# The transpose of a running block inverse: a second product beside each level's own in place of a turn, and other turns as 64x64 products, in an audio tower on eight cores

## What was changed

- `turn`, before one 128x128 transpose per chunk into one bank, becomes four products of 64x64 with `eye64` per chunk into two banks. It serves `turn_x1`, `turn_inverse_norms`, `x_first`, `hat`, `head_norm` and `turn_xn`.
- `level_t` is a product of the masked Y with XT, beside `level_z`, and waits for what `level_z` waits for. The last level now has `level_t` alone. The halves of partitions on which Y and XT lie alternate with the level (`seat_of`), and so do the banks (`y_pair`, `t_pair`).
- `project_g` is four 64x64 products where it was two of 64x128. `head_sum` is two instructions where it was one. The filling products of `keep_warm` (on a tile of zeros) are gone.
- The hats are turned ahead of the levels for quad 0, and the lists of all engines are in a new order.

```diff
             def turn(q, k, src, done):
                 for c in range(NCH):
-                    last = nc.tensor.transpose(bank(q, k)[:, c * P:(c + 1) * P], src[:, c * P:(c + 1) * P], eye[:])
+                    for a, b in CROSS:
+                        last = mm(bank(q, k + a)[dup[b], c * HALF:(c + 1) * HALF], src[dup[a], chunk_b(c, b)], eye64[dup[a]],
+                                  start=True, stop=True)
                 last.then_inc(S[q][done], 1)
...
+        def seat_of(lvl, a, b):
+            return a ^ (b if lvl % 2 else 0)
+        def y_pair(lvl):
+            return 2 * (lvl % 2)
+        def t_pair(lvl):
+            return y_pair(lvl) if lvl < LEVELS - 1 else 2
...
             def level_t(q, lvl):
-                pe.wait_ge(S[q]["z_ready"], 2 * lvl + 1)
-                turn(q, 2, Q[q].X.rearrange("p c a t -> p (c a t)"), "z_done")
+                t = Q[q]
+                pe.wait_ge(S[q]["y_ready"], nth(q, "y_ready", lvl + 1))
+                if lvl == 0:
+                    pe.wait_ge(S[q]["x_first_ready"], nth(q, "x_first_ready"))
+                else:
+                    pe.wait_ge(S[q]["z_ready"], 2 * lvl)
+                for c in range(NCH):
+                    for a, b in CROSS:
+                        at = dup[seat_of(lvl, a, b)]
+                        last = mm(bank(q, t_pair(lvl) + b)[dup[seat_of(lvl + 1, a, b)], c * HALF:(c + 1) * HALF], t.Y[at, c, b, :],
+                                  t.XT[at, c, b, :], start=True, stop=True)
+                last.then_inc(S[q]["z_done"], 1)
...
-                for a in range(2):
-                    mm(filled(bank(q, 1 + a)), w_g1[dup[a]], filled(Q[q].xm[dup[a], M_G, :]), start=True, stop=True).then_inc(S[q]["g1_proj"], 1)
+                for a, h in CROSS:
+                    last = mm(filled(bank(q, 1 + a)[dup[h], :]), w_g1[dup[a], h * HALF:(h + 1) * HALF], filled(Q[q].xm[dup[a], M_G, :]), start=True, stop=True)
+                    if a != h:
+                        last.then_inc(S[q]["g1_proj"], 1)
...
-                stt(Q[q].ogT, bank(q, 2), v(GN_W), Q[q].bv[:], ALU.mult, ALU.add).then_inc(S[q]["og_part"], 1)
+                for b in range(2):
+                    stt(fm(Q[q].ogT)[:, :, b, :], features_of(q, 2)[:, :, b, :], v(GN_W), fm(Q[q].bv[:])[:, :, b, :], ALU.mult, ALU.add).then_inc(
+                        S[q]["og_part"], 1)
...
             turn_x1(0)
-            keep_warm(1, 1, FILL)
             centre_h(1)
             project_early(0)
-            keep_warm(1, 1, FILL)
             project_late(0)
             project_r(0)
-            keep_warm(1, 1, FILL)
+            turn_x1(1)
             norms(0)
-            turn_x1(1)
...
             level_y(0, 1)
-            level_t(0, 0)
-            hat(0, 0)
             project_vb(1)
             level_z(0, 1)
+            level_t(0, 1)
```

More of the change, by code:

```diff
@@ L394, in chunk_b @@
                 return slice(c * P + b * HALF, c * P + b * HALF + HALF)
[L396 to L400, removed]
             def late_weights(q):
@@ L522, in turn_inverse_norms @@
                 pe.wait_ge(S[q]["kk_bc"], nth(q, "kk_bc"))
-                turn(q, 1, Q[q].inv_b, "kk_turned")
+                turn(q, 0, Q[q].inv_b, "kk_turned")
             def project_g2(q):
@@ L577, in hat @@
             def hat(q, k):
-                pe.wait_ge(S[q]["z_ready"], 2 * k + 1)
-                ready = ("bt_ready", "kt_ready")[k]
+                ready = ("kt_ready", "bt_ready")[k]
                 pe.wait_ge(S[q][ready], nth(q, ready))
-                turn(q, 3, (Q[q].bt, Q[q].kt)[k], "hats_turned")
+                if k == 0:
+                    pe.wait_ge(S[q]["g2_act"], nth(q, "g2_act"))
+                    pe.wait_ge(S[q]["bv_ready"], nth(q, "bv_ready"))
+                else:
+                    pe.wait_ge(S[q]["hats_ready"], 1)
+                turn(q, 2, (Q[q].kt, Q[q].bt)[k], "hats_turned")
             def level_y(q, lvl):
@@ L594, in level_y @@
                     for a, b in CROSS:
-                        last = mm(bank(q, b)[dup[a], c * HALF:(c + 1) * HALF], t.NA[dup[b], a, c, 0, :], inverse[dup[b], c, a, :],
+                        last = mm(bank(q, y_pair(lvl) + b)[dup[seat_of(lvl, a, b)], c * HALF:(c + 1) * HALF], t.NA[dup[b], a, c, 0, :], inverse[dup[b], c, a, :],
                                   start=True, stop=True)
@@ L605, in level_z @@
                     pe.wait_ge(S[q]["z_ready"], 2 * lvl)
-                    pe.wait_ge(S[q]["hats_ready"], nth(q, "hats_ready", min(lvl, 2)))
                 pe.wait_ge(S[q]["y_ready"], nth(q, "y_ready", lvl + 1))
                 for c in range(NCH):
[L609 to L617, removed]
+                    for a, b in CROSS:
+                        at = dup[seat_of(lvl, a, b)]
+                        last = mm(bank(q, 2 - y_pair(lvl) + a)[dup[b], c * HALF:(c + 1) * HALF], t.XT[at, c, b, :], t.Y[at, c, b, :],
+                                  start=True, stop=True)
                 last.then_inc(S[q]["z_done"], 1)
             def level_t(q, lvl):
-                pe.wait_ge(S[q]["z_ready"], 2 * lvl + 1)
-                turn(q, 2, Q[q].X.rearrange("p c a t -> p (c a t)"), "z_done")
+                t = Q[q]
+                pe.wait_ge(S[q]["y_ready"], nth(q, "y_ready", lvl + 1))
+                if lvl == 0:
+                    pe.wait_ge(S[q]["x_first_ready"], nth(q, "x_first_ready"))
+                else:
+                    pe.wait_ge(S[q]["z_ready"], 2 * lvl)
+                for c in range(NCH):
+                    for a, b in CROSS:
+                        at = dup[seat_of(lvl, a, b)]
+                        last = mm(bank(q, t_pair(lvl) + b)[dup[seat_of(lvl + 1, a, b)], c * HALF:(c + 1) * HALF], t.Y[at, c, b, :],
+                                  t.XT[at, c, b, :], start=True, stop=True)
+                last.then_inc(S[q]["z_done"], 1)
             def value(q, c, a, b):
@@ L628, in values_in @@
                 for a, b in CROSS:
-                    last = mm(bank(q, b)[dup[a], 0:D], Q[q].NA[dup[b], a, c, 1, :], value(q, c, a, b), start=True, stop=stop,
+                    last = mm(bank(q, b)[dup[a ^ b], 0:D], Q[q].NA[dup[b], a, c, 1, :], value(q, c, a, b), start=True, stop=stop,
                               skip_group_check=True)
@@ L640, in chunk_r @@
                 pe.wait_ge(S[q]["st_ready"], nth(q, "st_ready", 2 * c - 1))
[L641 to L644, removed]
+                for a, b in CROSS:
+                    last = mm(bank(q, b)[dup[a ^ b], 0:D], t.ar[dup[a], 0, chunk_b(c, b)], t.state[dup[a], b, :], start=False, stop=True,
+                              skip_group_check=True)
                 last.then_inc(S[q]["r_done"], 1)
@@ L657, in chunk_sa @@
                 for a, b in CROSS:
-                    last = mm(bank(q, 2 + a)[dup[b], SA:SA + D], t.XT[dup[a], c, b, :], t.r_sb[dup[a], b, :], start=(c == 0), stop=True,
+                    last = mm(bank(q, 2 + (a ^ b))[dup[b], SA:SA + D], t.XT[dup[a ^ b], c, b, :], t.r_sb[dup[a ^ b], b, :], start=(c == 0), stop=True,
                               skip_group_check=True)
@@ L670, in chunk_state @@
                 for a, b in CROSS:
-                    last = mm(bank(q, b)[dup[a], 2 * D:3 * D], t.bh_tm[dup[b], c * P + a * D:c * P + a * D + D], t.sa[dup[b], a, :],
+                    last = mm(bank(q, b)[dup[a], 2 * D:3 * D], t.bh_tm[dup[b], c * P + a * D:c * P + a * D + D], t.sa[dup[b], a ^ b, :],
                               start=False, stop=True, skip_group_check=True)
@@ L683, in chunk_o @@
                     for b in range(2):
-                        last = mm(bank(q, 2 + a)[dup[b], c * D:(c + 1) * D], t.RR[dup[b], a, c, 0, :], t.sa[dup[b], a, :],
+                        last = mm(bank(q, 2 + a)[dup[b], c * D:(c + 1) * D], t.RR[dup[b], a, c, 0, :], t.sa[dup[b], a ^ b, :],
                                   start=False, stop=True, skip_group_check=True)
@@ L704, in turn_xn @@
                 pe.wait_ge(S[q]["norm_done"], NORMS["ln2"])
-                turn(q, 1, Q[q].cent, "xn_turned")
+                turn(q, 0, Q[q].cent, "xn_turned")
             def router(q):
@@ L784, in _ @@
             conv(0, 2, range(3, 5))
+            conv(0, 1, range(0, 2))
             conv(0, 0, range(0, 2))
             conv(0, 0, range(2, 4))
-            conv(0, 1, range(0, 2))
             conv(0, 1, range(2, 4))
             conv(1, 2, range(0, 3))
+            late_weights(0)
+            centre_h(0)
             conv(1, 0, range(0, 2))
-            centre_h(0)
-            late_weights(0)
-            conv(1, 0, range(2, 4))
             conv(1, 2, range(3, 5))
             conv(1, 1, range(0, 2))
+            conv(1, 0, range(2, 4))
             conv(1, 1, range(2, 4))
             turn_x1(0)
-            keep_warm(1, 1, FILL)
             centre_h(1)
             project_early(0)
-            keep_warm(1, 1, FILL)
             project_late(0)
             project_r(0)
-            keep_warm(1, 1, FILL)
+            turn_x1(1)
             norms(0)
```

(186 more changed lines are left out.)

58 lines of the change are left out of this document (25 added, 33 removed).

## The computation

```python
h = _L0_tok_ref(x, ...)          # convolution of 8 taps, 128 -> 64 features, relu: 64 sequences x 248 tokens x 64
h = h + attn(_layernorm(h))      # a delta-rule recurrence over the tokens of each sequence
h = h + ffn(_layernorm(h))       # 8 experts (64 -> 128 -> 64, gelu), the top 2 of each token weighed by a softmax
# inside attn, per sequence and token t:
b_t = kk_t * a_t
sa = jnp.einsum('bvk,bk->bv', S, -kk_t)
S = S * dec_t[:, None, :] + sa[:, :, None] * b_t[:, None, :] + v_t[:, :, None] * k_t[:, None, :]
o_t = jnp.einsum('bvk,bk->bv', S, r_t)
```

## The kernel as it stood

| | |
|---|---|
| time, median of 3 runs | 137.83 us (137.54 to 138.16) |
| span of the profiled execution, slowest core | 137.0 us (the cores: 134.3 to 137.0) |
| TensorE (PE) busy | 118.1 us, 86%, 2774 instructions |
| VectorE (DVE) busy | 73.6 us, 54% |
| ScalarE (ACT) busy | 67.1 us, 49% |
| GpSimd (POOL) busy | 39.1 us, 29% |
| chain that ended last, by engine | PE 74%, DVE 9%, ACT 7%, DMA 4%, issue 2%, POOL 1% |
| granted TensorE clock | tenth 9 in all 40 slices |

### Its profile

How to read it: one execution, slowest core, us unless ns; L and a number is a source line. 1 busy time by engine, 2 the same in 40 slices (tenths; PEclk the granted TensorE clock), 3 DMA queues, 4 the chain that set the end, 5 groups by cost and what they waited for, 6 DMA issues and landing times.

```text
span 137.0 us, 6089 instructions; the slowest of 8 cores (134.3 to 137.0 us)
## 1 busy us (share of the span) xinstructions
PE 118.1 (86%) x2774; PEld 80.8 (59%) x2774; DVE 73.6 (54%) x155; ACT 67.1 (49%) x128; POOL 39.1 (29%) x68
## 2 busy tenths in 40 slices
PE   0099998999998999899898797869899999999980
PEld 0066675353365558688787576743656357795660
DVE  0350124969989887852423565575854853461450
ACT  4100254698965585345434351368357766435600
POOL 8103040525453410000000404003078000798330
PEclk9999999999999999999999999999999999999999
DMA  3770000500022000000000000000000000000004
GB/s 106 177 269 7 0 5 0 170 5 0 0 65 100 2 7 5 0 5 5 5 5 5 5 5 0 5 5 0 5 0 5 0 0 7 5 5 0 5 5 153
DMA packets 2090, 3.94 MB, mean 29 GB/s; under 512 B 144, under 2 KB 1168, under 8 KB 2064
## 3 DMA queue, kind: packets, MB, share of 16 engines
q1 hardware_dynamic: 2064, 3.55, 8.3%
HBM read 3.02 MB, written 0.52 MB: 26 GB/s over the span
## 4 chain that ended last, share of the span: by engine, by line
PE 74%; DVE 9%; ACT 7%; DMA 4%; issue 2%; POOL 1%; SPq 0%; DVEq 0%; ACTq 0%
PE psum L748 11%; PE psum L430 10%; PE psum L735 10%; PE psum L387 8%; PE psum L595 4%; DMA late<-in_x 4%; PE psum L611 3%; PE psum L462 3%; PE psum L558 2%; PE psum L439 2%; PE psum L776 2%; PE psum L762 1%; PE psum L671 1%; PE psum L472 1%; PE psum L658 1%
## 5 line engine op out<-in xcount | busy, mean ns | idle before, releaser
L332 POOL TENSOR_TENSOR st<-st,minus_half 128x8 f32<-128x8 f32 x6 | 10.3, 1712 | 54.6 <-DVE st L1245 54.6
L349 POOL TENSOR_TENSOR kT<-kT,early 128x512 f32<-128x512 f32 x12 | 15.1, 1275 | 18.2 <-DVE early L1425 17.9
L1101 ACT ACTIVATE early<-psum,rest 128x512 f32<-128x512 f32 x24 | 15.3, 690 | 3.8 <-PE psum L735 3.8
L735 PE MATMUL psum<-staged_hats,w_up 64*64 64x512 f32 x128 | 16.8, 605 | 0.1
L1425 DVE TENSOR_TENSOR early<-psum,conv_sum_gate 128x512 f32<-128x512 f32 x14 | 9.7, 690 | 10.9 <-PE psum L748 9.6
L748 PEld LDWEIGHTS psum<-rest,early 128*64 128x64 f32 x384 | 12.1, 138 | 5.7 <-issue 4.0
L748 PE MATMUL psum<-rest,early 128*64 128x64 f32 x384 | 13.3, 224 | 0.2 <-DVE kT L1425 0.2
L430 PE MATMUL psum<-late,w_step 128*64 128x248 f32 x32 | 5.6, 498 | 6.6 <-DMA late<-in_x 6.6
L1339 DVE TENSOR_TENSOR gate_rows<-psum,rest 128x512 f32<-128x512 f32 x10 | 6.9, 690 | 3.6 <-PE psum L595 3.6
L1076 ACT COPY aT_XT<-psum 128x512 f32<-128x512 f32 x8 | 4.7, 587 | 6.8 <-PE psum L387 6.8
L430 PEld LDWEIGHTS psum<-late,w_step 128*64 128x64 f32 x32 | 3.1, 179 | 7.9 <-issue 6.6
(11 more groups left out here) (210 smaller groups left out, 271.0 us busy)
## 6 DMA issues: line engine op xcount, KB each, us to landing
front<-in_front SPq DMA_DIRECT2D x1, 577.5 KB, 8.0
rest<-in_rest SPq DMA_DIRECT2D x1, 568.0 KB, 3.4
late<-in_x SPq DMA_DIRECT2D x2, 256.0 KB, 5.8
late<-in_x SPq DMA_DIRECT2D x1, 512.0 KB, 7.0
w_up<-in_up SPq DMA_DIRECT2D x1, 512.0 KB, 3.5
out<-sq_y SPq DMA_DIRECT2D x2, 256.0 KB, 3.0
first<-in_first SPq DMA_DIRECT2D x1, 268.0 KB, 3.6
```

The lines of the kernel that those rows point to most:

```text
L332: nc.gpsimd.tensor_tensor(Q[q].st[:, 1, :], Q[q].st[:, 0, :], minus_half[:], ALU.pow).then_inc(S[q]["norm_rstd"], 1)
L349: nc.gpsimd.tensor_tensor(t.acc[:], t.acc[:], t.product[:, e % 2, :], ALU.add).then_inc(S[q]["added"], 1)
L735: last = mm(bank(q, k)[dup[b], :], w_up[dup[a], e, b * HALF:(b + 1) * HALF], Q[q].xnT[dup[a], :], start=True, stop=True)
L1101: activation(Q[q].hid[e % HID_SLOTS][a], bank(q, UP_BANKS[n % len(UP_BANKS)]), ACT.Gelu, bias=b_up[:, e:e + 1]).then_inc(S[q]["act_done"], 1)
```

## A guess before measuring

It took TensorE's busy time and waits as the bound: 2.4 (turns) + 0.9 (levels) + 0.4 (filling products) - 0.1 (split head sum, busier VectorE) = 3.6 us, so 137.8 - 3.6 = 134.2 us, range 132.3 to 136.6 us.

## On the chip

Change in run time: +9.0%.

The kernel after takes 150.58 us (median of 4 runs, 150.22 to 155.17), before 137.91 us on the same chip: a ratio of 1.0904, with a 95% interval of 1.0843 to 1.0966. It is 9% slower, where 134.2 us were forecast. In the run of 155.17 us four cores were granted 0.84 to 0.93 of the clock on the mean; the two undisturbed runs took 150.32 and 150.84 us.

What follows compares the result with a forecast made beforehand.

Steps and rivals of the forecast that it cites:

- What bounds the kernel: Whole kernel: TensorE sets the time, busy for 118.1 of 137.0 us and 74% of the chain that ended last.
- The turns: The 22 turns: staying on array quarters and slightly shorter turns free 3.8 us of TensorE's queue, counted as 2.4 us.
- The levels: In the levels: computing the transpose beside the product lets both copies start one product apart, for 0.9 us.
- The filling products: Of three removed, two give nothing back; the third, ahead of the key norms, gives 0.4 us.
- a clock that stays full: Whole kernel: the granted clock was expected to stay full, with gaps of about a microsecond.
- The other side: Hats ahead of quad 0's scores and the new order open 4 us of queue waits: 138.6 us; slower had 0.08.

## Afterwards

### Why the prediction was wrong

It said 134.2 us, 3.6 us faster, and the kernel took 150.58 us, 12.7 us slower than before. The main cause is that TensorE ran out of instructions in the recurrence. A turn was 8 instructions (4 transposes and 4 weight loads). What replaced it, a turn of small products or a level's second product, is 64: 16 products in float32, each of which the trace has as two products and two weight loads. For the 22 turns that makes 22 x 56 = 1232 of the 1236 instructions that were added. The instructions come in blocks of 256, and from 53 to 81 us of the trace after seven blocks took 28.0 us, 4.0 us a block, while the array is through a block of small products in about 1.9 us, by an estimate from 64 of them in 0.47 us. At the ends of blocks it stood still, often in the middle of a group and for up to 1.8 us, in waits for which the profile shows no other engine and no transfer and which it names issue: 11.0 us in all.

The runs bear it out. With everything of the change kept, and its 14 turns outside the levels alone made of 16 instructions each, by transposes over half the array, the kernel took 143.4 us, 7.1 less. With the transposes of levels 0 to 3 also made again by such turns it took 142.9 us, and with four small products per chunk put back into all 22 turns of that kernel 149.9 us. These four hold the array for only 1.5 us more in all than the transposes (22 x 0.07 us). With two products of 64x128 per chunk in their place, which hold the array for 12.5 us more in all but are 704 instructions fewer, it took 151.2 us, 1.3 us more, and no wait named issue was left. Why a block took 4.0 us to come, no run shows.

Point by point:

- *What bounds the kernel.* The prediction took the busy time of TensorE, 118.1 of 137.0 us, for its limit and counted the microseconds that leave its queue. This is the step that failed. It put the number of instructions at nothing, which the page has in the same line (x2774 before, x3392 after). The busy time did not change, 117.8 us, and the time rose by 12.7. Before, that limit was hardly reached: between 65 and 70 us TensorE took 203 products and 195 weight loads, and had one wait named issue, of 0.24 us:

```profile
65.00:70.00 5.00, 4.58 (x203) 4.00 (x195) 1.87 (x6) 1.70 (x4) 0.00 (x0) 1.00 0.02 3
```

```profile
68.48 0.33 PE L684 MATMUL psum<-sa,late 64*64 64x64 f32 x4 [0.24 <-issue]
```

- *The turns, 2.4 us to be gained* by staying on quarters of the array and by a slightly shorter turn. The sizes were nearly right: a product followed by a turn of small products holds 0.51 us (49.83 to 50.34) and the turn 0.47 us, where 0.62 and 0.50 stood before and 0.46 for each was expected. The gain never reached the total, since in the recurrence the supply of instructions was the limit, and a turn cost eight times as many of them.
- *The levels, 0.9 us to be gained* by computing each transpose beside its product. The wait that this was to remove is gone: no product with the masked Y waits for the transpose any more, where 1.4 us were waited before. But on the same products 1.3 us of waits for VectorE's mask came in its place, and TensorE waits 1.6 us, where it did not before, for the copy of the last level's transpose, which now stands right ahead of its first use in the chunks. The new dependence as such is worth little: the kernel whose levels 0 to 3 are turned, with four products per turn, took 149.9 us, the kernel after 150.6, which is no clear difference.
- *The filling products, 0.4 us to be gained, and a clock that stays full.* What they gave back was not tried apart; the front as a whole grew by 3.1 us. That the clock survives without them in the front was right: no core shows less than the full clock ahead of the levels. That it stays full throughout was not: five of the eight cores lost clock in the recurrence (means of 0.974 to 0.988); core 1 was granted 0.94 from 55 to 60 us and 0.72 from 60 to 65 us, while TensorE was busy for 3.36 and 4.08 of each 5 us. It isn't the cause of the result, since the slowest core had a mean of 1.000. The kernel before, with 4.3 to 5.1 us of TensorE's waits in the recurrence, kept the full clock there on all cores; each of the six others, with 6.7 us or more, lost some of it on some cores.
- *The other side.* The danger was seen in the transposes of the hats, which now stand ahead of the scores, and in the new order, for 138.6 us. Some of it is there: with the instruction count almost that of before (5728) and the orders of after, the levels still begin 1.8 us later than before (44.7 against 42.9 us), of the 3.1 us that the kernel after loses in the front. Which of the moved steps does it, the hats, the order of the convolution or VectorE's list, was not tried apart and stays open. The greater loss, 7.5 us in the recurrence, was not named at all.

What is left between the 142.9 us of the kernel with all 22 turns by half-array transposes and the 137.9 us of before: 1.8 us of front, 0.8 us of recurrence and 0.5 us in the experts, by means over the cores. The 0.8 us lie on three cores, which took 46.4 to 48.2 us (the other five 44.6 to 45.4, before 45.2 on the mean); they had less than the full clock and 1.4 to 2.2 us of waits named issue. Four of the other five had less than the full clock too, with at most 0.8 us of such waits, so that the clock alone doesn't explain the three; how the two share the loss stays open. TensorE's wait for the copy of the last level's transpose is in this kernel too, 2.1 us of it on the slowest core, and no run took it out. The median time is set by the slowest core, so that a loss on any of them counts.

### What to carry to other kernels

When an operation is replaced by several smaller ones, count the instructions as well as the microseconds: in the traces here a float32 product is two products and two weight loads, a transpose is one of each. Where TensorE runs small products back to back (about 80 instructions per us between 65 and 70 us of the kernel before), the supply of instructions is a limit of its own, and the sign of it is a wait named issue inside a group, at distances of 256 instructions. Then look for a form that has fewer instructions and doesn't hold the array longer: transposes over half the array, with a quarter of the instructions in the turns, gave back 7.1 us of the 12.7. Fewer instructions alone are not enough: the same turns as two products of 64x128 per chunk, half the instructions but 0.57 us more on the array for each turn, made the kernel 2.4 us slower still.

### What the runs showed of the hardware that had not been expected

- TensorE's instructions arrive in blocks of 256 (packets of 16 KB: 22 for the 5548 instructions of before, 26 for the 6784 of after), and over 28 us of the kernel after a block took 4.0 us, with 3.4 us as the shortest. Long stretches of small products wait for it; in the experts' stretch, with products of 512 columns, the slowest core has no wait named issue.
- A turn as two float32 products of 64x128 per chunk holds TensorE for 1.04 us, as four of 64x64 for 0.47 us and as two transposes of 64x128 for 0.40 us. Over half the array the product of two passes takes 2.6 times as long as the transpose of the same data, and the four tiles win that back at the price of four times the instructions of the transposes.
- Cores of one chip that run the same program part in their clock: in the kernel with all its turns by half-array transposes, seven cores fell below the full clock in the recurrence and one did not, at a TensorE busy share that differs by little (core 5 at a clock of 0.83 and busy for 3.33, core 7 at the full clock and busy for 3.50 of 5 us from 55 to 60 us). The kernel before kept its full clock there on all cores.
